# Graph attention on eight cores: the order of TensorE's last source tiles, and who does the epilogue

**Profiler page.** The page is one execution under the profiler, slowest core; times in us unless marked ns, Lnnn a source line. Parts: engine busy times, 40 slices in busy tenths (PEclk is TensorE's granted clock), DMA queues, the critical chain, the costliest instruction groups (busy, mean ns, idle before and its releaser), DMA issues.

```text
span 254.0 us, 11557 instructions; the slowest of 8 cores (251.1 to 254.0 us)
## 1 busy us (share of the span) xinstructions
PE 226.9 (89%) x5335; PEld 220.2 (87%) x5335; DVE 230.9 (91%) x328; ACT 213.5 (84%) x197; POOL 18.3 (7%) x32
## 2 busy tenths in 40 slices
PE   1799885899999999999999999999999999649960
PEld 1648775899999999999999999999999999539960
DVE  2579999999999999999999999999999999953785
ACT  2079999998999999999999999999999999941120
POOL 1000007900000000000000000000000000020121
PEclk9999997999999999999999999999999999956996
DMA  5984778355565555566556555666666665000011
GB/s 89 292 301 108 224 176 233 107 172 179 182 188 192 172 174 170 170 174 184 183 179 185 179 176 168 172 173 178 180 191 184 183 172 170 4 0 3 5 45 41
DMA packets 13265, 39.75 MB, mean 156 GB/s; under 512 B 1568, under 2 KB 4000, under 8 KB 13216
## 3 DMA queue, kind: packets, MB, share of 16 engines
q1 hardware_dynamic: 12928, 39.00, 51.7%
q10 hardware_dynamic: 288, 0.00, 0.1%
HBM read 38.47 MB, written 0.52 MB: 154 GB/s over the span
## 4 chain that ended last, share of the span: by engine, by line
ACT 71%; PE 13%; issue 7%; DVE 4%; DMA 3%; SPq 0%; POOLq 0%; ACTq 0%; DVEq 0%; POOL 0%
ACT masks L410 65%; PE ps L361 5%; ACT feat L417 4%; PE ps L341 3%; DMA adj_f<-in_xT 3%; PE ps L365 2%; PE ps L329 2%; ACT hs L423 2%; DVE val L513 1%; ACT L445 1%; DVE masks L509 0%; ACT hs L457 0%; DVE masks L485 0%; POOLq L72 0%; ACTq L406 0%
## 5 line engine op out<-in xcount | busy, mean ns | idle before, releaser
L361 PE MATMUL ps<-feat,masks 128*128 128x66 f16 x4096 | 196.9, 195 | 9.2 <-DVE masks L509 5.7
L361 PEld LDWEIGHTS ps<-feat,masks 128*128 128x128 fp8e4 x4096 | 182.2, 99 | 10.2 <-DVE masks L509 6.5
L410 ACT ACTIVATE masks<-d_rows,s_all 128x1024 fp8e4<-128x1024 f32 x133 | 177.7, 1485 | 0.1
L365 PE MATMUL ps<-feat,adj_f 128*128 128x132 f16 x1024 | 146.5, 225 | 0.7 <-issue 0.7
L485 DVE TENSOR_SCALAR masks<-d_rows,s_all 128x1024 fp8e4<-128x1024 f32 x123 | 97.4, 841 | 0.8 <-ACT d_rows L431 0.8
L509 DVE TENSOR_TENSOR masks<-masks,adj_f 128x1024 f32<-128x1024 f32 x64 | 77.1, 1207 | 1.2 <-issue 1.2
L365 PEld LDWEIGHTS ps<-feat,adj_f 128*128 128x128 fp8e4 x1024 | 67.1, 98 | 0.8 <-issue 0.8
L329 PE MATMUL ps<-w_ext,adj_f 128*128 128x136 f32 x128 | 18.2, 303 | 3.4 <-DMA adj_f<-in_xT 1.9
L329 PEld LDWEIGHTS ps<-w_ext,adj_f 128*128 128x128 f32 x128 | 17.0, 208 | 4.2 <-DMA adj_f<-in_xT 2.2
L520 DVE TENSOR_TENSOR feat<-val,feat 128x1024 f16<-128x1024 f32 x16 | 19.5, 1224 | 0.0
L513 DVE TENSOR_TENSOR val<-hs,wgt_n 128x1024 f32<-128x1024 f32 x16 | 19.5, 1222 | 0.0
(11 more groups left out here) (59 smaller groups left out, 46.1 us busy)
## 6 DMA issues: line engine op xcount, KB each, us to landing
adj_f<-in_adj SPq DMA_DIRECT2D x64, 512.0 KB, 3.9
adj_f<-in_xT SPq DMA_DIRECT2D x8, 512.0 KB, 10.7
xb<-in_x_own SPq DMA_DIRECT2D x1, 512.0 KB, 6.7
out_rows<-hs SPq DMA_DIRECT2D x4, 128.0 KB, 1.8
w_nat<-in_w_nat SPq DMA_DIRECT2D x1, 64.0 KB, 2.6
w_ext<-in_w_t SPq DMA_DIRECT2D x1, 64.0 KB, 2.8
bias_rows<-in_bias SPq DMA_DIRECT2D x1, 64.0 KB, 7.7
att<-in_att_src ACTq DMA_DIRECT2D x1, 0.5 KB, 2.8
```

Source lines behind the costliest of these rows:

```text
L361: pe.matmul(ps[:, t, h * HALF:(h + 1) * HALF], m_f8[:, slot, nodes, h], feat[:, jt, h, level * HALF:(level + 1) * HALF], start=jt == 0 and ...
L365: mm = pe.matmul(ps[:, t, ALONE:SUMS], a_f8[:, slot, nodes, 3], by_level[:, jt, level, 1, :, :], start=False, stop=jt == NT - 1 and level ...
L410: op = act.activation(m_f8[:, i % RING, :, h], d_rows[:, h, :], ACT.Sigmoid, bias=s_all[:, i, h:h + 1], saturate=False)
```

**Old kernel.**

| | before |
|---|---|
| time, median of 3 runs | 256.81 us (256.71 to 257.12) |
| profiled execution, its own time | 255.74 us |
| profiled execution, span of the slowest core | 254.0 us |
| busy: TensorE, VectorE, ScalarE | 226.9, 230.9, 213.5 us |
| last mask of the last source tile ready | 226.7 us |
| last matmul | 245.8 us |
| ten matmuls at full clock, at half clock | 0.38, 0.66 us |

**Task.**

```python
h_prime = (x @ weight.T).reshape(n, heads, f_out)           # x 8192x128, 4 heads of 32
alpha_src = jnp.sum(h_prime * att_src, axis=-1)
alpha_dst = jnp.sum(h_prime * att_dst, axis=-1)
C = alpha_src[None, :, :] + alpha_dst[:, None, :]
adj_t = adj_matrix.T[..., None]                             # adj 8192x8192 of 0 and 1
tau = adj_t * jnp.exp(jnp.maximum(0.2 * C, C))
att_weights = tau / jnp.sum(tau, axis=1, keepdims=True)
z = jnp.einsum('mnh,nhf->mhf', adj_t * att_weights, h_prime).reshape(n, heads * f_out) + bias
out = layernorm(x + z)                                      # mean and variance of each row, eps 1e-5
```

**Change tried.** The last four source tiles, not six, go destination by destination. ScalarE's copy of the sums is taken out: VectorE reads them from PSUM, in three operations for a pair. For the first three pairs of destinations GpSimd also works out `-mean * rstd`, and ScalarE normalises as `y * rstd + shift`; VectorE normalises the last pair.

```diff
@@ -29,7 +29,7 @@
 HIGH_LAG = 1
 LOW_LAG = 2
 PART = 2
-LAST_BY_TILE = 6
+LAST_BY_TILE = 4
 CUT = 2.0 ** -6
 GROUPS = ((0, 1), (1, 2), (2, 4), (4, 8))
 
@@ -119,6 +119,8 @@
         var_eps = sb("var_eps", [P, DT])
         rstd = sb("rstd", [P, DT])
         minus_half = sb("minus_half", [P, DT])
+        minus_mean = sb("minus_mean", [P, DT])
+        shift = sb("shift", [P, DT])
 
 
         x_cols = adj_f
@@ -132,11 +134,11 @@
 
 
         hs_flat = hs[:, :, :].rearrange("p t k -> p (t k)")
-        sums = hs_flat[:, 0:DT * SUMS].rearrange("p (t v) -> p t v", t=DT)
-        by_head = sums[:, :, 0:ALONE].rearrange("p t (h q v) -> p t h q v", h=HEADS, q=2)
-        tail = sums[:, :, ALONE:SUMS].rearrange("p t (h v) -> p t h v", h=HEADS)
-        y = hs_flat[:, DT * SUMS:DT * (SUMS + HF)].rearrange("p (t k) -> p t k", t=DT)
-        main = hs_flat[:, DT * (SUMS + HF):DT * (SUMS + HF + HEADS * V)].rearrange("p (t h v) -> p t h v", t=DT, h=HEADS)
+        by_head = ps[:, :, 0:ALONE].rearrange("p t (h q v) -> p t h q v", h=HEADS, q=2)
+        all_edges = ps[:, :, ALONE:SUMS]
+        y = hs_flat[:, 0:DT * HF].rearrange("p (t k) -> p t k", t=DT)
+        main_rows = hs_flat[:, DT * HF:DT * (HF + HEADS * V)].rearrange("p (t k) -> p t k", t=DT)
+        main = main_rows.rearrange("p t (h v) -> p t h v", h=HEADS)
         m_f8 = masks[:, :, :].bitcast(F8).rearrange("p r (n h) -> p r n h", h=4)
         a_f8 = adj_f[:, :, :].bitcast(F8).rearrange("p r (n h) -> p r n h", h=4)
         by_level = feat[:, :, :, :].rearrange("p t h (l k v) -> p t l k h v", l=2, k=2)
@@ -183,12 +185,13 @@
         masks_ready = sem("masks_ready")
         tile_used = sem("tile_used")
         sums_done = sem("sums_done")
-        sums_out = sem("sums_out")
         epi = sem("epi")
         xb_ready = sem("xb_ready")
         mv_ready = sem("mv_ready")
         rstd_step = sem("rstd_step")
-        norm_done = sem("norm_done")
+        shift_ready = sem("shift_ready")
+        norm_by_scalar = sem("norm_by_scalar")
+        norm_by_vector = sem("norm_by_vector")
         stored = sem("stored")
 
         def group_of(jt):
@@ -247,7 +250,10 @@
                     sp.dma_start(xb[:, :, :], x_own.rearrange("(t p) k -> p t k", p=P)).then_inc(own_in, 16)
                     sp.dma_start(bias_rows[:, :], bias.rearrange("(a n) -> a n", a=1).to_broadcast([P, HF])).then_inc(own_in, 16)
             for k in range(NPART):
-                sp.wait_ge(norm_done, k + 1)
+                if k < NPART - 1:
+                    sp.wait_ge(norm_by_scalar, k + 1)
+                else:
+                    sp.wait_ge(norm_by_vector, 1)
                 sp.dma_start(out[k * PART * P:(k + 1) * PART * P, :].rearrange("(t p) k -> p t k", p=P),
                              y[:, part(k), :]).then_inc(stored, 16)
             sp.wait_ge(stored, 16 * NPART)
@@ -291,11 +297,16 @@
                              bias_rows[:, :].rearrange("p (a n) -> p a n", a=1).to_broadcast([P, DT, HF]),
                              ALU.add).then_inc(xb_ready, 1)
 
+
             for k in range(NPART):
                 gp.wait_ge(mv_ready, k + 1)
+                gp.tensor_scalar(minus_mean[:, part(k)], mean_var[:, part(k), 0], -1.0, 1.0, ALU.mult, ALU.mult)
                 gp.tensor_scalar(var_eps[:, part(k)], mean_var[:, part(k), 1], EPS, 1.0, ALU.add, ALU.mult).then_inc(rstd_step, 1)
                 gp.wait_ge(rstd_step, 2 * k + 1)
                 gp.tensor_tensor(rstd[:, part(k)], var_eps[:, part(k)], minus_half[:, part(k)], ALU.pow).then_inc(rstd_step, 1)
+                if k < NPART - 1:
+                    gp.wait_ge(rstd_step, 2 * k + 2)
+                    gp.tensor_tensor(shift[:, part(k)], minus_mean[:, part(k)], rstd[:, part(k)], ALU.mult).then_inc(shift_ready, 1)
 
         @block.tensor
         def _(pe):
@@ -452,9 +463,12 @@
                 for n in pieces_at(i - HIGH_LAG):
                     high(n)
 
-            for k in range(NPART):
-                act.wait_ge(sums_done, (k + 1) * PART)
-                act.activation(sums[:, part(k), :], ps[:, part(k), 0:SUMS], ACT.Copy).then_inc(sums_out, 1)
+
+            for k in range(NPART - 1):
+                act.wait_ge(shift_ready, k + 1)
+                for t in range(part(k).start, part(k).stop):
+                    op = act.activation(y[:, t, :], y[:, t, :], ACT.Identity, bias=shift[:, t:t + 1], scale=rstd[:, t:t + 1])
+                op.then_inc(norm_by_scalar, 1)
 
         @block.vector
         def _(dve):
@@ -601,21 +615,18 @@
 
             def attention(k):
                 tiles = part(k)
-                dve.wait_ge(sums_out, k + 1)
+                dve.wait_ge(sums_done, tiles.stop)
                 if k == 0:
                     dve.wait_ge(q_ready, 1)
-                for t in range(tiles.start, tiles.stop):
-                    op = dve.scalar_tensor_tensor(out=tail[:, t, :, :], in0=tail[:, t, :, :], scalar=1.0 / ADJ8,
-                                                  in1=by_head[:, t, :, 1, :], op0=ALU.mult, op1=ALU.subtract)
-                op.then_inc(epi, 1)
-                for t in range(tiles.start, tiles.stop):
-                    op = dve.tensor_tensor(main[:, t, :, :], by_head[:, t, :, 0, :],
-                                           q_own[:, t, :].rearrange("p (h o) -> p h o", o=1)
-                                           .to_broadcast([P, HEADS, V]), ALU.mult)
-                op.then_inc(epi, 1)
+                dve.tensor_tensor(main[:, tiles, :, :], by_head[:, tiles, :, 0, :],
+                                  q_own[:, tiles, :].rearrange("p t (h o) -> p t h o", o=1)
+                                  .to_broadcast([P, PART, HEADS, V]), ALU.mult).then_inc(epi, 1)
+                dve.wait_ge(epi, k * EPI + 1)
+                dve.scalar_tensor_tensor(out=main_rows[:, tiles, :], in0=all_edges[:, tiles, :], scalar=1.0 / ADJ8,
+                                         in1=main_rows[:, tiles, :], op0=ALU.mult, op1=ALU.add).then_inc(epi, 1)
                 dve.wait_ge(epi, k * EPI + 2)
-                dve.tensor_tensor(main[:, tiles, :, :], main[:, tiles, :, :], tail[:, tiles, :, :],
-                                  ALU.add).then_inc(epi, 1)
+                dve.tensor_tensor(main[:, tiles, :, :], main[:, tiles, :, :], by_head[:, tiles, :, 1, :],
+                                  ALU.subtract).then_inc(epi, 1)
 
                 dve.wait_ge(epi, k * EPI + 3)
                 dve.reciprocal(inv_den[:, tiles, :], main[:, tiles, :, FO]).then_inc(epi, 1)
@@ -644,13 +655,12 @@
                     op = dve.bn_aggr(mean_var[:, t, :], stats[:, t, :])
                 op.then_inc(mv_ready, 1)
 
-            def normalise(k):
-                tiles = part(k)
-                dve.wait_ge(rstd_step, 2 * k + 2)
-                for t in range(tiles.start, tiles.stop):
+            def normalise_last():
+                dve.wait_ge(rstd_step, 2 * NPART)
+                for t in range(part(NPART - 1).start, part(NPART - 1).stop):
                     op = dve.tensor_scalar(y[:, t, :], y[:, t, :], mean_var[:, t, 0:1], rstd[:, t:t + 1],
                                            ALU.subtract, ALU.mult)
-                op.then_inc(norm_done, 1)
+                op.then_inc(norm_by_vector, 1)
 
             for i in range(EARLY_STEPS, NT):
                 compare(i)
@@ -664,9 +674,7 @@
             for k in range(NPART):
                 attention(k)
                 residual_stats(k)
-                if k > 0:
-                    normalise(k - 1)
-            normalise(NPART - 1)
+            normalise_last()
 
 
 def kernel(x, adj, L0_gnn_weight, L0_gnn_att_src, L0_gnn_att_dst, L0_gnn_bias):
```

**Effect.** The kernel now needs 3.1% less time.

The change makes the kernel faster: the ratio to the kernel before is 0.969 (95% interval 0.966 to 0.973) in the first comparison, and 0.977 (0.975 to 0.980) when both were run again. The kernel after took 248.4 to 249.0 us and, the second time, 249.4 to 250.1 us; the kernel before took 255.8 to 257.1 and 254.7 to 256.2.

A forecast was written before the change was run, and what follows sets the result against it. Bounds: TensorE's work after the last mask, then VectorE's epilogue. First pair at 228.6 us, four pairs to 242.6 to 243.4, plus a tail of 3.9 and 0.25: span about 247, 7 less; time 249.9, range 248.4 to 251.8.

The forecast's parts named there:

- the last variance: VectorE's epilogue: first pair ready at 228.6 us, four pairs of 3.5 to 3.7 end at 242.6 to 243.4, against 250.1.
- the tail behind it: From the last variance to the span's end: stays 3.9 us, plus about 0.25 for the new GpSimd operation.
- The last step: From span to time: span about 247 us, 7 us less, giving a predicted time of 249.9 us.
- TensorE's remaining work: Behind the last mask: 29 units left, not 43; 10.9 us at full clock, done at 237.6 instead of 245.8.
- The clock: TensorE behind the last mask: the stretch at granted clock 0.50, where 43 units take 19 us, should mostly go.
- the 14 units: TensorE's work by destination: 14 units of ten matmuls (5.3 us) move into idle time before the last mask.
- VectorE becomes the limit: End stage: pairs come every 3.0 us, but each costs VectorE 3.5 to 3.7 us.
- The epilogue: Work on the sums: ScalarE's copy (0.83 us) goes, three normalisations leave VectorE, GpSimd's new operation adds about 0.25 us.
- Reading from PSUM: VectorE's three operations on 264 elements: about the same time as five smaller ones, perhaps 0.2 us longer a pair.
- The way to slower: Clock stays low for all 29 units (19.1 us), operations from PSUM take twice as long: 257.6 us; chance of slower 0.03.

**Why the prediction was right.**

The forecast was 249.9 us in a range of 248.4 to 251.8; the kernel after took 248.4 to 250.1 us. The main cause is the order. With only four of the last source tiles left to be done destination by destination, TensorE does two more tiles for all destinations while it would have waited for masks, and has 29 units left behind the last mask, not 43 (a unit is the ten matmuls of one source and one destination tile). With this constant alone changed, the mean span of a core fell from 252.2 to 247.45 us; with the full change it fell to 245.8.

The sum held step by step on the slowest core: I put the last variance at 242.6 to 243.4 us, and it was ready at 242.41; I put the tail behind it at 4.15 us, and it was 4.3; I put the span at about 247, and it was 246.7. The last step was looser. I took 7 us off a median of 256.81 us, though the span that I had read belongs to an execution of 255.74; from that one the forecast would have been 248.7 us, and the profiled execution after took 248.41, just inside the range.

- *TensorE's remaining work.* I said 10.9 us at full clock, last matmul at 237.6: it was 11.1 us and 237.56 on the slowest core. Ahead of the last mask I had TensorE idle for about 1.4 us; it idled 1.94 us there.
- *The clock.* I said that the stretch at half clock behind the last mask would mostly go. It went on six of eight cores; on two the granted clock still fell to 0.50 for 3.4 us, and TensorE needed 12.5 to 12.6 us instead of 11.1. My price for the low clock was the least exact term: of the 8.2 us by which I let TensorE end sooner, 2.9 were not the 14 units and so were the clock's. With TensorE kept busy by added matmuls in the old order, its work behind the last mask took 16.4 us instead of 18.6 on average, and the mean span fell by 2.0 us. I had priced it from one core, where those units took 19.0 us, the longest of all eight. The Trainium skill ("TensorE: Matmul & The Clock Gate", Part 1, "What's actually happening") says that "the default state is throttled, and activity releases the throttle"; the trace agrees, 1.00 behind the last mask with TensorE kept busy and 0.50 without.
- *VectorE becomes the limit.* I said that pairs would come every 3.0 us and cost VectorE 3.5 to 3.7. On the slowest core they cost 3.4 to 3.5, from 228.58 to 242.41, 13.8 us in all, with no wait after the first. So of the 7.4 us that TensorE saves behind the last mask on most cores (a mean of 18.57 to 11.13), the order alone brought 5.1 us from the last mask to the end; the rest was lost behind VectorE.
- *The epilogue.* Behind the new order, taking out ScalarE's copy (0.83 us ahead of the first pair) and reading PSUM in three operations brought 0.9 us from the last mask to the end. The normalisations taken off VectorE brought 0.75 us more (20.2 us, and 20.9 to 21.0 with them put back alone): two of them were ahead of the last variance, and the added GpSimd operation (0.26 us from start to start) is in that number. In the old order the same epilogue brought only 0.6 us behind the last matmul, since VectorE waited for TensorE there anyway. In the mean spans the two halves together are worth 6.4 us, one by one 4.8 (order) and 0.8 (epilogue).
- *Reading from PSUM.* I allowed 0.2 us a pair for it; nothing came of it. The subtraction that reads PSUM took 0.43 us for 264 elements, the addition from SBUF in its place before 0.43. The Trainium skill ("VectorE: DVE Perf Modes", "The TRN2 errata") gives a VectorE operation a fixed 120 cycles with its source in PSUM and 58 with its source in SBUF, at 0.96 GHz, by estimate 0.06 us more an operation; these rows don't show it.
- *The way to slower.* I feared a clock that stays low for all 29 units. This happened in part only: on the two cores where the clock fell it cost 1.0 and 1.3 us from the last mask to the end.

What stays open: the two comparisons gave 3.1% and 2.3%. The mean spans agree better, 6.5 us less in the first (one profiled execution of the kernel before) and 6.4 in the second. The first comparison's four times of the kernel before have no record of their cores, and three of them (256.7 to 257.1 us) lie above all seven of the second (254.7 to 256.2), where every core is on record; so 2.3% is the better founded. An execution's time also lies 1.7 to 3.2 us above its slowest span, and the last mask comes up to 2.5 us apart on the cores of one execution; no run shows what sets either. Nor does one show why the clock fell on two cores in the new order and not on the other six.

**What to carry to other kernels.**

When an engine must wait for its inputs near the end, look at what else it could do with inputs that are already there, and reorder only as much of the tail as the next stage needs: here two source tiles fewer in the reordered part moved 14 of 43 units (of ten matmuls each) into idle time. Then ask at once which engine sets the end after that, and what it costs per item against the new interval; taking work off it was worth 1.6 us of mean span with the new order and 0.8 with the old, of which 0.6 lay behind the last matmul. And price a stretch at low clock over all cores, not from the slowest alone.

**What the runs showed of the hardware.**

- TensorE's granted clock fell from 1.00 (2.4 GHz) to 0.50 (1.2 GHz) on all eight cores of the kernel before, where TensorE did ten matmuls (0.38 us) at a time and idled up to 2.0 us between; on the slowest core it was still at 0.51 in the stretch to 232.8 us, behind 6 us of dense work. In the kernel after, one idle time of 1.94 us behind dense work left it at 1.00 on the slowest core; on two other cores of that execution, with idle times of 1.86 and 1.96 us, it fell to 0.50 for 3.4 us. In four further profiled executions with the new order it fell so on 2 of 23 cores.
- VectorE operations on 264 float32 elements took 0.43 us, from PSUM as from SBUF, for the first pair too, while TensorE was still writing other banks.
- ScalarE took 0.88 us to normalise two tiles of 128x128 with a scale and a shift per row, VectorE 0.57 to 0.60 us.
